# An expert-weight loop on eight cores: two token tiles per pass of the up projection, two passes of the down projection behind it

### What does this kernel compute?

```python
def _L0_ffn_ref(x, router_w, up_w, down_w):
    B, S, D = (2, 4096, 1024)
    H = 4096
    E = 8
    K = 4
    router_logits = jnp.einsum('bsd,de->bse', x, router_w)
    routing_weights = jax.nn.softmax(router_logits, axis=-1)
    topk_weights, topk_indices = jax.lax.top_k(routing_weights, K)
    topk_weights = topk_weights / jnp.sum(topk_weights, axis=-1, keepdims=True)
    h = jnp.einsum('bsd,edh->bseh', x, up_w)
    h = jax.nn.gelu(h)
    expert_outputs = jnp.einsum('bseh,ehd->bsed', h, down_w)
    gathered = jnp.take_along_axis(expert_outputs, topk_indices[:, :, :, None], axis=2)
    output = jnp.sum(topk_weights[:, :, :, None] * gathered, axis=2)
    return output
...
    x = x + _L0_attn_ref(_layernorm(x, axis=-1), L0_attn_W_qkv, L0_attn_W_proj, L0_attn_b_proj)
    x = x + _L0_ffn_ref(_layernorm(x, axis=-1), L0_ffn_router_w, L0_ffn_up_w, L0_ffn_down_w)
```

### Which lines change?

The four token tiles of a stage are taken in two pairs. For a pair the order is now gate and up of the first tile, gate and up of the second, down of the first, down of the second. For this the gated activations and the spread gate each have two buffers (`gh2`, `ge2`), and the gate matmul has two PSUM banks. The normalized activations no longer stay in SBUF: one buffer `y_pair` of 1024 columns is loaded (2 MB) from DRAM for every pair of every stage, on SyncE's queue, once the up matmuls of the pair before are done. On that same queue lie the output stores of the last stage, and each transfer of it waits for the one before.

```diff
-            gh_bf = Ec(nc.sbuf_tensor("gh_bf", [128, HCH * 512], BF16))
-            y_all = Ec(nc.sbuf_tensor("y_all", [128, CCH * 2048], BF16))
-            ge_bf = Ec(nc.sbuf_tensor("ge_bf", [128, 512], BF16))
+            gh2 = [Ec(nc.sbuf_tensor(f"gh{i}", [128, HCH * 512], BF16)) for i in range(2)]
+            y_pair = Ec(nc.sbuf_tensor("y_pair", [128, CCH * 1024], BF16))
+            ge2 = [Ec(nc.sbuf_tensor(f"ge{i}", [128, 512], BF16)) for i in range(2)]
...
-            nc.sync.wait_ge(sy.sem, ev_y_all_st)
-            ev_yall = sy.dma(nc.sync, 
-                AP(y_all, 0, [[CCH * 2048, 128], [2048, CCH], [1, 2048]]),
-                AP(yscr, 0, [[TOK, 128], [128 * TOK, CCH], [1, 2048]]))
...
+            def c_down(s, t):
+                nc.tensor.wait_ge(sv.sem, ev_gh[(s, t, HCH - 1)])
+                for oc in range(CCH):
...
+                if s == 2 * E - 1:
+                    nc.sync.wait_ge(sv.sem, ev_acc[(s, t, CCH - 1)])
+                    sy.dma(nc.sync,
+                        AP(outT, t * 512, [[TOK, 128], [128 * TOK, CCH], [1, 512]]),
+                        AP(acc, t * 4096, [[NT * 4096, 128], [512, CCH], [1, 512]]))
...
-                for t in range(NT):
...
+                for tp2 in range(2):
+                    t0, t1 = 2 * tp2, 2 * tp2 + 1
+                    if (s, tp2) == (0, 0):
+                        nc.sync.wait_ge(sy.sem, ev_y_all_st)
+                    nc.sync.wait_ge(st.sem, EB_C.get("ypair_free", 0))
+                    sy.dma(nc.sync,
+                        AP(y_pair, 0, [[CCH * 1024, 128], [1024, CCH], [1, 1024]]),
+                        AP(yscr, tp2 * 1024, [[TOK, 128], [128 * TOK, CCH], [1, 1024]]))
+                    nc.tensor.wait_ge(sy.sem, sy.n)
+                    c_gate(s, t0)
+                    c_up(s, t0)
+                    c_gate(s, t1)
+                    c_up(s, t1)
+                    EB_C["ypair_free"] = st.n
+                    if tp2 == 0:
+                        nc.tensor.wait_ge(sg.sem, ev_dn_ld)
+                    c_down(s, t0)
+                    c_down(s, t1)
```

More of the change, by code:

```diff
@@ L906, in build_program @@
             gt_bf = [Ec(nc.sbuf_tensor(f"gt{i}", [128, 512], BF16)) for i in range(2)]
-            nc.sync.wait_ge(sy.sem, ev_y_all_st)
-            ev_yall = sy.dma(nc.sync,
-                AP(y_all, 0, [[CCH * 2048, 128], [2048, CCH], [1, 2048]]),
-                AP(yscr, 0, [[TOK, 128], [128 * TOK, CCH], [1, 2048]]))
-            ev_up_used, ev_dn_used = {}, {}
-            ev_gelu, ev_gh, ev_acc, ev_dnmm, ev_gee = {}, {}, {}, {}, {}
+            ev_up_used, ev_dn_used, EB_C = {}, {}, {}
@@ new lines, in build_program, with c_gate @@
+            ev_gelu, ev_gh, ev_acc, ev_gee = {}, {}, {}, {}
+            def c_gate(s, t):
+                e = s // 2
+                kprev = (s, t - 2) if t >= 2 else (s - 1, NT - 2 + t)
+                if kprev in ev_gee:
+                    nc.tensor.wait_ge(sc.sem, ev_gee[kprev])
+                li = nc.tensor.matmul(
+                    ps[4 + t % 2][:, 0:512],
+                    cbf[0:8, CB_SELG + e * 128:CB_SELG + (e + 1) * 128],
+                    gates_fm[0:8, t * 512:(t + 1) * 512],
+                    start=True, stop=True)
+                ev_g = st.inc(li)
+                nc.scalar.wait_ge(st.sem, ev_g)
+                if (kprev[0], kprev[1], HCH - 1) in ev_gh:
+                    nc.scalar.wait_ge(sv.sem, ev_gh[(kprev[0], kprev[1], HCH - 1)])
+                li = nc.scalar.copy(ge2[t % 2][:, :], ps[4 + t % 2][:, 0:512])
+                ev_gee[(s, t)] = sc.inc(li)
@@ new lines, in c_up @@
+            def c_up(s, t):
+                for hc in range(HCH):
+                    bk = ps[hc % 2]
+                    pv = (s, t, hc - 2) if hc >= 2 else (
+                        (s, t - 1, HCH - 2 + hc) if t >= 1 else
+                        (s - 1, NT - 1, HCH - 2 + hc))
+                    if pv in ev_gelu:
+                        nc.tensor.wait_ge(sc.sem, ev_gelu[pv])
+                    for cc in range(CCH):
+                        li = nc.tensor.matmul(
+                            bk[:, 0:512],
+                            up_bf[:, cc * 2048 + hc * 128:
+                                  cc * 2048 + (hc + 1) * 128],
+                            y_pair[:, cc * 1024 + (t % 2) * 512:
+                                   cc * 1024 + (t % 2 + 1) * 512],
+                            start=(cc == 0), stop=(cc == CCH - 1))
+                    evu = st.inc(li)
+                    nc.scalar.wait_ge(st.sem, evu)
+                    if pv in ev_gh:
+                        nc.scalar.wait_ge(sv.sem, ev_gh[pv])
+                    li = nc.scalar.activation(gt_bf[hc % 2][:, :], bk[:, 0:512],
+                                              AF.Gelu_apprx_tanh)
+                    ev_gelu[(s, t, hc)] = sc.inc(li)
+                    nc.vector.wait_ge(sc.sem, ev_gelu[(s, t, hc)])
+                    if hc == 0:
+                        nc.vector.wait_ge(sc.sem, ev_gee[(s, t)])
+                        nc.vector.wait_ge(st.sem, ev_acc.get(
+                            ((s, t - 2) if t >= 2 else (s - 1, NT - 2 + t), "dnmm"), 0))
+                    li = nc.vector.tensor_tensor(
+                        gh2[t % 2][:, hc * 512:(hc + 1) * 512],
+                        gt_bf[hc % 2][:, :], ge2[t % 2][:, :], ALU.mult)
+                    ev_gh[(s, t, hc)] = sv.inc(li)
+                ev_up_used[s] = st.n
@@ new lines, in c_down @@
+            def c_down(s, t):
+                nc.tensor.wait_ge(sv.sem, ev_gh[(s, t, HCH - 1)])
+                for oc in range(CCH):
+                    bk = ps[2 + oc % 2]
+                    pv = (s, t, oc - 2) if oc >= 2 else (
+                        (s, t - 1, CCH - 2 + oc) if t >= 1 else
+                        (s - 1, NT - 1, CCH - 2 + oc))
+                    if pv in ev_acc:
+                        nc.tensor.wait_ge(sv.sem, ev_acc[pv])
+                    for hc in range(HCH):
+                        li = nc.tensor.matmul(
+                            bk[:, 0:512],
+                            dn_bf[:, hc * 1024 + oc * 128:
+                                  hc * 1024 + (oc + 1) * 128],
+                            gh2[t % 2][:, hc * 512:(hc + 1) * 512],
+                            start=(hc == 0), stop=(hc == HCH - 1))
+                    evd = st.inc(li)
+                    nc.vector.wait_ge(st.sem, evd)
+                    li = nc.vector.tensor_tensor(
+                        acc[:, t * 4096 + oc * 512:t * 4096 + (oc + 1) * 512],
+                        acc[:, t * 4096 + oc * 512:t * 4096 + (oc + 1) * 512],
+                        bk[:, 0:512], ALU.add)
+                    ev_acc[(s, t, oc)] = sv.inc(li)
+                ev_acc[((s, t), "dnmm")] = st.n
+                ev_dn_used[s] = st.n
+                if s == 2 * E - 1:
[3 more added lines that the diff above has]
+                        AP(acc, t * 4096, [[NT * 4096, 128], [512, CCH], [1, 512]]))
@@ L937, in build_program @@
                 if s == 0:
-                    nc.tensor.wait_ge(sy.sem, ev_yall)
                     nc.tensor.wait_ge(sc.sem, ev_gates_done)
-                for t in range(NT):
[L941 to L1018, removed]
@@ L1020, in build_program @@
-            dump("gh_bf", gh_bf[:, :], (128, HCH * 512), BF16)
+                for tp2 in range(2):
[16 more added lines that the diff above has]
+                    c_down(s, t1)
@@ L1022, in build_program @@
+            dump("gh_bf", gh2[0][:, :], (128, HCH * 512), BF16)
         nc.sync.wait_ge(sy.sem, sy.n)
```

### Where does the old version spend its time?

The page is one execution under the profiler, slowest core; times in us unless marked ns, Lnnn a source line. Parts: engine busy times, 40 slices in busy tenths (PEclk is TensorE's granted clock), DMA queues, the critical chain, the costliest instruction groups (busy, mean ns, idle before and its releaser), DMA issues.

```text
span 4885.6 us, 48064 instructions; the slowest of 8 cores (4876.4 to 4885.6 us)
## 1 busy us (share of the span) xinstructions
PE 4142.0 (85%) x18335; PEld 1826.6 (37%) x18704; DVE 1114.5 (23%) x2372; ACT 836.9 (17%) x1398; POOL 109.5 (2%) x153
## 2 busy tenths in 40 slices
PE   3994553299999999999999999999999999999999
PEld 1441211144444444444444444444444444444444
DVE  2223345221212121212121212121112121212222
ACT  1231211111111111111111111111111111111111
POOL 0000000000000000000000000000000000000000
PEclk7997776699999999999999999999999999999999
DMA  5121201403030303031213131212121212121121
GB/s 88 30 44 26 44 26 35 103 9 61 9 61 9 58 12 55 15 52 18 52 18 52 18 51 19 48 22 44 26 44 26 44 26 42 28 37 33 35 52 52
DMA packets 81392, 186.24 MB, mean 38 GB/s; under 512 B 3088, under 2 KB 19600, under 8 KB 81168
## 3 DMA queue, kind: packets, MB, share of 16 engines
q0 software_dynamic: 67024, 157.31, 19.0%
q1 hardware_dynamic: 14144, 25.83, 1.6%
HBM read 327.85 MB, written 12.58 MB: 70 GB/s over the span
## 4 chain that ended last, share of the span: by engine, by line
PE 62%; DMA 25%; DVE 5%; another core or an unknown queue 4%; issue 3%; ACT 1%; DVEq 0%; POOLq 0%; ACTq 0%; POOL 0%; SPq 0%
PE ps L998 27%; PE ps L964 25%; DMA w<-upw 11%; DMA dn_bf<-downw 11%; PE ps L307 4%; PE ps L679 1%; PE ps L608 1%; DMA wqkv<-wqkvT 1%; PE ps L153 1%; DVE qp L557 0%; DMA xbfA<-xT 0%; DMA xf32h<-xT 0%; PE ps L157 0%; DVE gcmp L778 0%
## 5 line engine op out<-in xcount | busy, mean ns | idle before, releaser
L998 PE MATMUL ps<-gh_bf,dn_bf 128*128 128x512 bf16 x8028 | 1803.8, 384 | 183.7 <-DMA dn_bf<-downw 100.4
L964 PE MATMUL ps<-y_all,w 128*128 128x512 bf16 x8027 | 1804.4, 384 | 9.8 <-issue 1.2
L998 PEld LDWEIGHTS ps<-gh_bf,dn_bf 128*128 128x128 bf16 x8192 | 805.7, 99 | 1181.9 <-issue 250.7
L964 PEld LDWEIGHTS ps<-y_all,w 128*128 128x128 bf16 x8192 | 804.2, 99 | 996.9 <-issue 65.1
L975 ACT ACTIVATE gt<-ps 128x512 bf16<-128x512 f32 x1024 | 611.3, 597 | 1195.6 <-PE ps L964 1173.0
L982 DVE TENSOR_TENSOR gh_bf<-gt,ge_bf 128x512 bf16<-128x512 bf16 x1024 | 435.3, 425 | 1587.9 <-ACT gt L975 1587.8
L1007 DVE TENSOR_TENSOR acc<-acc,ps 128x512 f32<-128x512 f32 x512 | 351.8, 687 | 1604.9 <-PE ps L998 1567.1
L953 ACT CAST ge_bf<-ps 128x512 bf16<-128x512 f32 x64 | 37.4, 585 | 2100.6 <-PE ps L944 2100.6
L307 PE MATMUL ps<-wqkv,xlnA 128*128 128x512 bf16 x998 | 226.0, 381 | 45.9 <-DMA wqkv<-wqkvT 43.6
L307 PEld LDWEIGHTS ps<-wqkv,xlnA 128*128 128x128 bf16 x1024 | 98.4, 98 | 166.2 <-issue 55.6
L944 PE MATMUL ps<-gates_fm,cbf 8*128 8x512 bf16 x64 | 27.7, 433 | 156.2 <-DMA w<-upw 156.2
(11 more groups left out here) (85 smaller groups left out, 688.1 us busy)
## 6 DMA issues: line engine op xcount, KB each, us to landing
w<-upw POOLq DMA_DIRECT2D x64, 1024.0 KB, 8.4
dn_bf<-downw POOLq DMA_DIRECT2D x64, 1024.0 KB, 8.5
xbfA<-xT POOLq DMA_DIRECT2D x8, 1024.0 KB, 9.0
xf32h<-xT SPq DMA_DIRECT2D x16, 512.0 KB, 3.6
outT<-acc SPq DMA_DIRECT2D x4, 2048.0 KB, 7.2
wqkv<-wqkvT POOLq DMA_DIRECT2D x4, 1536.0 KB, 11.5
x_bfB<-xT POOLq DMA_DIRECT2D x4, 1024.0 KB, 9.3
yscr<-y SPq DMA_DIRECT2D x4, 1024.0 KB, 4.4
```

Of the source, the lines that this page charges most:

```text
L964: li = nc.tensor.matmul(bk[:, 0:512], up_bf[:, cc * 2048 + hc * 128: cc * 2048 + (hc + 1) * 128], y_all[:, cc * 2048 + t * 512: cc * 2048 ...
L998: li = nc.tensor.matmul(bk[:, 0:512], dn_bf[:, hc * 1024 + oc * 128: hc * 1024 + (oc + 1) * 128], gh_bf[:, hc * 512:(hc + 1) * 512], start ...
```

### How fast was the old version?

| what | value |
|---|---|
| time, median of 2 runs | 5158.71 us (4889.26 and 5428.16) |
| the profiled execution's own time | 4887.3 us |
| its span, slowest core | 4885.6 us |
| spans of the eight cores | 4876.4 to 4885.6 us |
| mean granted TensorE clock, by core | 0.927 to 0.931 |
| PE busy | 4142.0 us, 85% of the span |
| PEld busy | 1826.6 us, 37% |
| DVE busy | 1114.5 us, 23% |
| ACT busy | 836.9 us, 17% |
| first gate matmul of the expert part | at 947.6 us |

### Faster or slower?

The kernel now needs 7.2% less time.

The changed kernel takes 4539.4 us (median of 11 runs). Against the kernel before the ratio is 0.9279, with a 95% interval of 0.9241 to 0.9316. The four lowest runs of the kernel before took 4886 to 4889 us, so about 348 us went.

The account below looks back on a forecast made before the run. The prediction took PE to set the time in the expert part, its idle time being what can be won: 4889 - 275 - 65 + 20 = 4569 us, given as 4570 us, between 4535 and 4650.

Parts of the forecast that it names:

- The main cause: At 15 later stages, two blocks (55.6 us) cover each load of about 36 us, so 107.8 and 94.6 us of waits go.
- The handoff: At 47 changes from up to down, the second tile's up matmuls cover the last gate product: 72.7 us of waits go.
- The clock: After stage boundaries the clock is lower for a while; most of 4.5 us comes back 15 times: 65 us.
- The added cost: In the last stage the second pair's activation load stands behind output stores, so PE waits about 20 us; other reloads hidden.
- waits of the 15 later stages: PE's waits for up weights, down weights and gate products in the expert part all go: 275 us.
- The strongest way to the other side: Throttle grants PE about 0.93 clock throughout 3600 us of matmuls, adding 270 to 340 us, for about 4890 us.

### Why was the prediction right?

The prediction gave 4570 us, between 4535 and 4650, with a chance of 0.94 for faster by over 2%; measured were 4539.4 us, a ratio of 0.9279, so the side and the range held. The range held by 4 us only, for every term that was left out goes the same way.

**The main cause** is that each weight load now lies behind two blocks of matmuls (55.6 us) instead of one (27.8 us). A load takes 36 to 41 us (the down load issued at 2178.43 us in the kernel before had landed at 2214.4, the up load issued at 2227.68 us in the changed one at about 2269), so with one block PE waited at every change of weights, and with two it does not. Before the change the 15 later stages waited 107.8 us for up weights and 94.6 us for down weights; after it, none. The proof is the changed kernel with nothing but the release of the loads set back to one block: with the up load alone 147.7 us of waits and 180.7 us of span returned, with both loads 365.9 us of waits and 443.2 us of span, a kernel slower than the one before the change (4981.87 us in its lowest run, against 4898.90 us beside it). One thing the prediction passed over: the down load of the kernel before was held up by its queue too. Its buffer was free when the last down matmul ended, at 2170.2 us, but it stood behind the up load and was issued only when that had landed:

```profile
2178.43 0.74 POOL L58 DMA_DIRECT2D dn_bf<-downw  x1 [8.04 <-DMA w<-upw]
```

So the two waits hung together. In the changed kernel the up load is done before the down buffer comes free. What a queue of its own for the down load would have given in the old order was not tested.

**The handoff.** The prediction said that the second tile's up matmuls would cover the first tile's last GELU and gate product, 72.7 us of waits. They do: PE never waits between up and down. This part is worth less alone than its waits say. With only these waits covered in the kernel before, it took 0.9886 of its time (56 us less; the profiled spans, taken on two occasions, differ by 41.7 us), since 40.9 us of them turned into longer waits for up weights. With the loads covered as well, the sum below needs the whole 72.7 us; covered loads with open handoffs were not run.

**The clock.** The prediction took 65 us for the slower clock behind long waits. In the trace of the kernel before, the first tile of the stage at 2178 us lasted 60.48 us without its wait (65.85 us from one gate matmul to the next, less 5.37) against 55.84 us for a tile without long waits. Over all 15 such tiles it was 59.38 to 61.48 us, 60.38 in the mean: 4.54 us more, 15 times, 68.2 us. The first stage's down block, 30.43 us for 27.79, adds 2.6 us. The clock in five-microsecond windows of the kernel before, through an up wait and the block behind it (window, length, busy us and count of PE, PEld, DVE, ACT and POOL, then PEclk, the granted clock as a share of 2.4 GHz, the DMA share and GB/s):

```profile
2165.00:2170.00 5.00, 5.00 (x24) 2.16 (x22) 0.69 (x1) 0.00 (x0) 0.33 (x1) 1.00 0.47 95
2170.00:2175.00 5.00, 0.15 (x1) 0.00 (x0) 0.69 (x1) 0.00 (x0) 0.39 (x1) 0.88 0.74 122
2175.00:2180.00 5.00, 1.88 (x5) 0.64 (x6) 0.00 (x0) 0.58 (x1) 0.74 (x1) 0.50 0.44 88
2180.00:2185.00 5.00, 4.78 (x15) 1.84 (x15) 0.42 (x1) 0.60 (x1) 0.00 (x0) 0.60 1.09 167
2185.00:2190.00 5.00, 5.00 (x25) 2.29 (x24) 1.27 (x3) 1.79 (x3) 0.74 (x1) 1.00 0.38 52
```

The granted clock falls from 2.4 GHz (1.00) to 1.2 GHz (0.50) within the wait of 8 us, and comes back after PE has worked again for some microseconds: between 2180 and 2185 PE is nearly always busy and gets through 15 matmuls, in the next window 25. The Trainium skill, page TensorE: Matmul & The Clock Gate, Part 1, says the same: "the default state is throttled, and activity releases the throttle". This trace agrees, with 0.50 and 1.00. The waits of 1.5 us did no such thing: the down blocks behind them took the full-clock 27.79 us, and with these waits removed and the long ones kept, the blocks behind the long waits still took 30.60 us.

**The added cost.** The prediction gave 20 us for the one reload that stands behind output stores on its queue. It was 16.8 us of wait and 2.6 us of slow clock behind it, 19.4; with the stores put behind the reload, 17.7 us of span went. The other reloads took 11.7 us in the median, as the 12 us predicted, and no wait of PE stands behind them.

**Where the 30 us between 4570 and 4539 lay.** Only terms that were left out or kept low; no step of the argument fell:

| term | predicted | measured |
|---|---|---|
| waits of the 15 later stages | -275 | -275.1 |
| first stage: down load 5.8, gate product 1.5 | not counted | -7.3 |
| clock behind long waits | -65 | -70.8 |
| shorter tile, put down to the refill of PE at each handoff, 0.165 us x 64 | not counted | -10.6 |
| start of the expert part, 947.6 to 943.05 us | not counted | -4.5 |
| reload behind the stores | +20 | +19.4 |
| sum | -320 | -348.9 (span: -348.5) |

The refill is what is left between two tiles without long waits; that it is PE starting afresh behind a wait is inferred, not shown. Before the change one went from gate matmul to gate matmul so:

```profile
2243.97 0.39 PE L944 MATMUL ps<-gates_fm,cbf 8*128 8x512 bf16 x1
...
2301.34 0.38 PE L944 MATMUL ps<-gates_fm,cbf 8*128 8x512 bf16 x1
```

That is 57.37 us, less the wait of 1.53 us 55.84; a pair after the change takes 111.35 us (1280.09 to 1391.44), 55.68 us a tile. The earlier start goes together with 2 MB of activations loaded beside the first weights instead of 4; that this is its cause was not tested.

**The strongest way to the other side** was that a PE without pauses would be granted a clock near 0.93 throughout, for about 4890 us. It did not happen in the executions compared: over 3150 us without one idle microsecond the granted clock is 1.00. The 0.93 of the kernel before was a mean over the whole span, with the stretches at half clock in it. The Trainium skill, page TensorE: Matmul & The Clock Gate, section Seeing it yourself, has a rule for that way: once three cores of a die run dense matmuls, a current limit takes the whole die to 1.95 GHz (13/16 of full speed) and holds it there while the load lasts. The profiled execution differs from it, with all eight cores at 1.00 from 1190 to 4340 us, and for its time the measurement decides. A clock at that level does occur, though: in the profiled execution of the kernel with the up load released late, core 2 was at 0.81 (13/16) from 4000 to 4100 us, with PE busy 99.29 of the 100 us, while core 4 of the other die kept a mean of 0.98 from 1190 to 4600 us. So its absence in the executions compared is in part their luck, and no rule for other kernels.

### What carries over to other kernels?

Set the time of a single-buffered load against the work that stands between the last use of the old content and the first use of the new; if it overruns by a few microseconds, an order that puts two blocks of work there saves the wait, and also the slow clock that followed the waits of 5 to 17 us here, another 2.2 to 2.5 us each (waits of 1.5 us cost no clock). Look at the queue as well: a load can be late because another stands ahead of it. A short wait that stands ahead of a late load gains less than its length by itself: here 74 us of them were covered, and 41 us came back as longer waits for the load. When a tile that stayed resident is reloaded instead to make room, look at what lies ahead of the reload on its queue, in the last iteration above all.

### What did the runs show of the hardware that was not expected?

A reload of activations of 2 MB on SyncE's queue lengthens a quarter of a weight load (1 MB as written) on GpSimd's queue that runs at the same time. In the changed kernel both start where the up matmuls of a stage end (GpSimd's issues, [idle before <-releaser]):

```profile
2227.68 0.70 POOL L58 DMA_DIRECT2D w<-upw  x1 [140.34 <-PE ps L938]
2241.95 0.71 POOL L58 DMA_DIRECT2D w<-upw  x1 [13.57 <-DMA w<-upw]
2250.96 0.70 POOL L58 DMA_DIRECT2D w<-upw  x1 [8.30 <-DMA w<-upw]
2259.89 0.71 POOL L58 DMA_DIRECT2D w<-upw  x1 [8.24 <-DMA w<-upw]
```

The first quarter is waited for 13.57 us and the others 8.30 and 8.24 us. Over all 15 boundaries the first took 13.3 to 14.5 us from its issue to the next, and the second and third 8.9 us in the mean. The Trainium skill, page Trainium Kernel Development and Optimization, section Key Constraints, states that transfers of all issuing engines run on the same 16 DMA engines and interleave; this trace agrees in so far as the weight quarter is slower beside the reload, though it doesn't show where they meet. In the changed kernel it costs nothing, for about 13 us stay between the end of the load (some 2269 us, an estimate from the last issue and 8.9 us) and the next use (2282.3 us). With only one block of cover for the down weights a reload started beside the last quarter of that load; the wait was 13.3 us where 8.3 were expected, and this overlap is part of it.
